# Last LayerNorm of a fused block: inverse root by Newton steps on VectorE, groups copied out of their banks, and the first chunks' products in another order

**Trace summary.** One profiled execution on the slowest core, in us unless ns is written; L12 is line 12 of the kernel. 1 busy time (PEld: TensorE's weight loads), 2 busy tenths in 40 slices (PEclk: granted clock), 3 DMA queues, 4 the chain that ended last, 5 costly groups with the idle time before them and its releaser, 6 DMA issues. The chain is left out here.

```text
span 385.6 us, 7106 instructions; the slowest of 8 cores (381.4 to 385.6 us)
## 1 busy us (share of the span) xinstructions
PE 354.7 (92%) x2758; PEld 230.1 (60%) x2758; DVE 233.7 (61%) x396; ACT 222.7 (58%) x466; POOL 102.8 (27%) x111
## 2 busy tenths in 40 slices
PE   0976979999999899999999989999999899999996
PEld 0675976225998678433354677224999688433332
DVE  3904535886678895889743824887578895611111
ACT  1544745775237954856554644876136974865662
POOL 2750000000000689999950000000000580101000
PEclk9975989999999999999999989999999999999999
DMA  7521046100000000000101005200000000000111
GB/s 193 187 60 37 1 167 146 30 2 0 3 0 0 3 1 2 0 2 0 71 3 48 26 25 120 56 0 2 2 3 0 2 1 2 0 3 0 71 49 48
DMA packets 5521, 13.15 MB, mean 34 GB/s; under 512 B 1008, under 2 KB 4336, under 8 KB 5232
## 3 DMA queue, kind: packets, MB, share of 16 engines
q1 hardware_dynamic: 5488, 12.70, 11.4%
HBM read 5.24 MB, written 3.21 MB: 22 GB/s over the span
## 5 line engine op out<-in xcount | busy, mean ns | idle before, releaser
L1285 ACT ACTIVATE big<-ps,up_b 128x448 f32<-128x448 f32 x112 | 62.5, 635 | 38.1 <-PE ps L1102 38.0
L1102 PE MATMUL ps<-u_sb,up_w 64*128 64x448 f32 x224 | 55.5, 565 | 0.1
L1514 POOL MEMSET tk<- 112x8 f32 x14 | 1.6, 112 | 181.3 <-PE ps L1029 181.3
L1117 PE MATMUL ps<-big,kept_w 128*64 128x448 f32 x224 | 47.4, 550 | 0.0
L478 DVE TENSOR_REDUCE ln_sum<-sq 112x8 f32<-112x512 f32 x42 | 28.4, 681 | 26.9 <-ACT sq L713 16.4
L1329 DVE TENSOR_SCALAR big<-ps,kept_w 128x392 f32<-128x392 f32 (+1 forms) x64 | 37.9, 635 | 10.5 <-PE ps L923 9.7
L1172 ACT ACTIVATE big<-ps,kept_w 128x392 f32<-128x392 f32 (+1 forms) x64 | 34.8, 595 | 15.2 <-PE ps L923 13.6
L1102 PEld LDWEIGHTS ps<-u_sb,up_w 64*128 64x128 f32 x224 | 20.8, 186 | 32.4 <-ACT big L1285 15.3
L923 PE MATMUL ps<-parts,l_w 32*128 32x392 f32 (+1 forms) x256 | 33.1, 550 | 0.0
L474 DVE SCALAR_TENSOR_TENSOR x<-xin,first_w,x 128x880 f32<-128x880 f32 (+4 forms) x14 | 30.9, 2208 | 0.4
L1006 PE MATMUL ps<-kv_w,flat 128*112 128x256 f32 x112 | 29.3, 383 | 1.1 <-ACT flat L1240 1.0
(11 more groups left out here) (148 smaller groups left out, 656.6 us busy)
## 6 DMA issues: line engine op xcount, KB each, us to landing
parts<-parts SPq DMA_DIRECT2D x24, 98.0 KB, 2.2
xin<-in_x_dram SPq DMA_DIRECT2D x1, 1568.0 KB, 9.3
out_dram<-ostage SPq DMA_DIRECT2D x2, 672.0 KB, 3.0
big<-in_prep_dram SPq DMA_DIRECT2D x1, 1089.0 KB, 12.7
x<-parts SPq DMA_DIRECT2D x16, 56.0 KB, 2.0
parts<-parts SPq DMA_DIRECT2D x8, 112.0 KB, 2.3
out_dram<-ostage SPq DMA_DIRECT2D x2, 448.0 KB, 2.5
out_dram<-ostage SPq DMA_DIRECT2D x4, 224.0 KB, 1.9
```

What stands on the lines that cost most here:

```text
L1102: pe.matmul(bank(UP_BANKS[job], CH), up_w[rows, u * P:(u + 1) * P], u_sb[rows, c % U_SLOTS, :], start=True, stop=True).then_inc(up_mm, 1)
L1117: mm = pe.matmul(ps[b * C:(b + 1) * C, DOWN_BANKS[c], 0:CH], wt["w_down"][:, u * C:(u + 1) * C], m_hid[:, c % 2, 2 * u + b, :], start=(u = ...
L1285: act.activation(m_hid[:, c % 2, j, :], bank(UP_BANKS[job], CH), ACT.Gelu, bias=up_b[:, j // 2:j // 2 + 1]).then_inc(gelu_out, 1)
```

**Timings so far.**

| | before |
|---|---|
| time, median of 3 runs | 387.08 us (386.51 to 387.56) |
| profiled execution: time | 387.42 us |
| profiled execution: span of the slowest core | 385.6 us (cores 381.4 to 385.6) |
| TensorE products, busy | 354.7 us, 92% |
| VectorE, busy | 233.7 us, 61% |
| ScalarE, busy | 222.7 us, 58% |
| GpSimd, busy | 102.8 us, 27% |
| mean granted TensorE clock of the slowest core | 0.973 |

**Reference program.**

```
x = depthwise_conv3x3(x) + x                       # x: 32 x 56 x 56 x 64, float32
x = x + afno(ln(x, n1), w1, b1, w2, b2)            # rfft2, block MLP, shrink, irfft2
x = ln(x, n2)
x = x + galerkin(x)                                # k, v: LayerNorm over each head; (k^T v) / N; q (k^T v) wo
x = ln(x, n3)                                      # (x - mean) * rsqrt(var + 1e-5) * g + b
x = x + gelu(x @ w_up.T + b_up) @ w_down.T + b_down   # 64 -> 512 -> 64, exact gelu
```

**Change tried.** The last LayerNorm's inverse root is computed on VectorE in two batches (groups 0 and 1, groups 2 to 6): a first guess by integer arithmetic on the bits of the number, and three Newton steps, eleven small operations in all. Squares go to a buffer with a slot for each group. ScalarE copies groups 1 to 6 out of their banks into `tk`, and VectorE scales them there. A one-element-wide GELU (`gelu_ready`) is issued on ScalarE before the squares. All seven groups of products are issued before the first transpose, and `keep_busy(3)` is gone. Chunk 0's downs go ahead of chunk 1's ups, half a chunk at a time. Chunk 1's copy of u moves from ScalarE to VectorE, and the convolution taps that VectorE computes in chunks 0 to 4 go from 1, 2, 2, 2, 1 to 0, 2, 2, 2, 2.

```diff
--- before.py
+++ after.py
@@ -65,18 +65,20 @@
 
 XT_BANK = 0
 DOWN_BANKS = (7, 6, 7, 6, 7, 0, 1)
-UP_FIRST = [7, 2, 1, 3, 4, 2, 1, 3]
-UP_LAST = [2, 3, 4, 7]
-UP_BANKS = UP_FIRST + [1 + (job + 3) % 4 for job in range(len(UP_FIRST), NCH * 2 * UC - len(UP_LAST))] + UP_LAST
+UP_FIRST = [1, 2, 3, 4, 5, 6, 1, 2]
+UP_LAST = [3, 4, 7, 2]
+UP_BANKS = UP_FIRST + [1 + (job + 2) % 4 for job in range(len(UP_FIRST), NCH * 2 * UC - len(UP_LAST))] + UP_LAST
 U_SLOTS = 3
-U_ACT = 2
-
-LN3_ORDER = (0, 2, 1, 3, 4, 5, 6)
+U_ACT = 1
+
+
+LN3_BATCHES = ((0, 2), (2, 7))
+NEWTON_STEPS = 3
 NEXT_BANKS = (5, 6)
 NEXT_DVE = NCH - 2
 STORES = ((0, 3), (3, 2), (5, 1), (6, 1))
 VALUES_DVE = tuple(range(0, KV_JOBS, 3)) + (KV_JOBS - 1,)
-NEXT_TAPS = (1, 2, 2, 2, 1, 0, 0)
+NEXT_TAPS = (0, 2, 2, 2, 2, 0, 0)
 ZW = KW * 2
 DW = 2 * ZW
 KP = (KW + 1) // 2
@@ -280,6 +282,7 @@
         big = big[:, :].rearrange("p (n u t) -> p n u t", n=2, t=CH)
         f_hid = big
         m_hid = big
+        x4_sq = big[:, 1, :, :].rearrange("p u t -> p (u t)").rearrange("p (g c) -> p g c", c=BANK)
 
         kc = big[:, 0, 0:7, :].rearrange("p a b -> p (a b)")[:, 0:6 * BANK].rearrange(
             "p (n c) -> p n c", c=BANK)
@@ -297,7 +300,8 @@
         kv_sum, kv_std = (sb("kv_" + n, [P, 2, BANK // DH]) for n in ("sum", "std"))
         tap_p = sb("tap_p", [P, (NCH - NEXT_DVE) * CH])
         kv_rstd = sb("kv_rstd", [P, 4, BANK // DH])
-        eps = sb("eps", [P, 1])
+        eps, gelu_ready = sb("eps", [P, 1]), sb("gelu_ready", [P, 1])
+        ln_half, ln_prod = sb("ln_half", [P, NT * 2]), sb("ln_prod", [P, NT * 2])
         kv_masked, kvt = sb("kv_masked", [P, P]), sb("kvt", [P, P])
         t1 = sb("t1", [P, P])
         mix = sb("mix", [P, P])
@@ -336,8 +340,8 @@
         kvt_ready, kv_chain, t1_mm, t1_out, mix_mm, mix_ready = (
             sem(n) for n in ("kvt_ready", "kv_chain", "t1_mm", "t1_out", "mix_mm", "mix_ready"))
 
-        x4_mm, ln3_sq, ln3_sum, ln3_std, ln3_rstd, ln3_out = (
-            sem(n) for n in ("x4_mm", "ln3_sq", "ln3_sum", "ln3_std", "ln3_rstd", "ln3_out"))
+        x4_mm, x4_kept, ln3_sq, ln3_sum, ln3_guess, ln3_rstd, ln3_out = (
+            sem(n) for n in ("x4_mm", "x4_kept", "ln3_sq", "ln3_sum", "ln3_guess", "ln3_rstd", "ln3_out"))
         ut_mm, u_act, u_dve, up_mm, gelu_out, down_mm, res_out, o_out = (
             sem(n) for n in ("ut_mm", "u_act", "u_dve", "up_mm", "gelu_out", "down_mm", "res_out", "o_out"))
         all_sems = range(sems[0].num, sems[-1].num + 1)
@@ -1067,7 +1071,7 @@
 
                     def u_transposes(c):
 
-                        pe.wait_ge(ln3_out, LN3_ORDER.index(c) + 1)
+                        pe.wait_ge(ln3_out, c + 1)
                         if c >= 1:
                             wait_u(pe, c - 1)
                         for s in range(4):
@@ -1082,9 +1086,7 @@
                             mm = pe.matmul(ps[0:T2, g, s * P:(s + 1) * P], x3[:, (4 * g + s) * T2:(4 * g + s + 1) * T2], mix[:, :],
                                            start=True, stop=True)
                         mm.then_inc(x4_mm, 1)
-                        if g == 4:
-                            u_transposes(0)
-                    keep_busy(3)
+                    u_transposes(0)
 
                     def up(c, jobs):
 
@@ -1093,7 +1095,7 @@
                             if UP_BANKS[job] in UP_BANKS[:job]:
                                 pe.wait_ge(gelu_out, job - UP_BANKS[:job][::-1].index(UP_BANKS[job]))
                             elif UP_BANKS[job] < NT // 4:
-                                pe.wait_ge(ln3_out, LN3_ORDER.index(UP_BANKS[job]) + 1)
+                                pe.wait_ge(x4_kept, UP_BANKS[job])
                             if job >= len(UP_BANKS) - len(UP_LAST) and UP_BANKS[job] in DOWN_BANKS:
                                 pe.wait_ge(o_out, 5)
                             if j == 0:
@@ -1110,7 +1112,8 @@
                         elif u == 0 and c == NCH - 1:
                             pe.wait_ge(gelu_out, len(UP_BANKS) - UP_BANKS[::-1].index(DOWN_BANKS[c]))
                         elif u == 0:
-                            pe.wait_ge(gelu_out, len(UP_FIRST) - UP_FIRST[::-1].index(7))
+                            if DOWN_BANKS[c] in UP_FIRST:
+                                pe.wait_ge(gelu_out, len(UP_FIRST) - UP_FIRST[::-1].index(DOWN_BANKS[c]))
                             if c >= 2:
                                 pe.wait_ge(o_out, c - 1)
                         for b in range(2):
@@ -1121,7 +1124,16 @@
                             mm.then_inc(down_mm, 1)
 
 
-                    for c in range(NCH):
+                    up(0, range(4))
+                    u_transposes(1)
+                    up(0, range(4, 8))
+                    for half in range(2):
+                        for u in (2 * half, 2 * half + 1):
+                            down(0, u)
+                        up(1, range(4 * half, 4 * half + 4))
+                        if half == 0:
+                            u_transposes(2)
+                    for c in range(2, NCH):
                         for half in range(2):
                             us = (2 * half, 2 * half + 1)
                             for u in us:
@@ -1133,7 +1145,7 @@
                             for u in us:
                                 if (c - LN1_FROM) * UC + u in range(NT // 4) and not final:
                                     ln1_product(pe, (c - LN1_FROM) * UC + u)
-                            if c >= 1:
+                            if c >= 2:
                                 for u in us:
                                     down(c - 1, u)
                     for u in range(UC):
@@ -1255,9 +1267,11 @@
                     def ln3_square(g):
 
                         act.wait_ge(x4_mm, g + 1)
-                        if g >= 2:
-                            act.wait_ge(ln3_sum, g - 1)
-                        act.activation(sq[0:T2, g % 2, :], bank(g, BANK, T2), ACT.Square, scale=C ** -0.5).then_inc(ln3_sq, 1)
+                        act.activation(x4_sq[0:T2, g, :], bank(g, BANK, T2), ACT.Square, scale=C ** -0.5).then_inc(ln3_sq, 1)
+
+                    def x4_copy(g):
+
+                        act.activation(tk[0:T2, g * BANK:(g + 1) * BANK], bank(g, BANK, T2), ACT.Copy).then_inc(x4_kept, 1)
 
                     def u_copy(c):
 
@@ -1266,17 +1280,18 @@
                         act.activation(u_sb[:, c % U_SLOTS, :], bank(XT_BANK, CH), ACT.Copy).then_inc(u_act, 1)
 
 
-                    for g in range(NT // 4 + 1):
-                        if g < NT // 4:
-                            ln3_square(g)
+                    act.activation(gelu_ready[:, :], eps[:, :], ACT.Gelu)
+                    for g in range(NT // 4):
+                        ln3_square(g)
+                        if g == NT // 4 - 1:
+                            u_copy(0)
                         if g >= 1:
-                            act.wait_ge(ln3_sum, g)
-                            deviations(act, g - 1, g, ln3_std)
-                        if g == 4:
-                            u_copy(0)
+                            x4_copy(g)
 
 
                     for c in range(NCH):
+                        if c == 1:
+                            act.wait_ge(ln3_sum, NT // 4)
                         if c >= 2:
                             act.wait_ge(down_mm, c - 1)
                         for j in range(2 * UC):
@@ -1284,8 +1299,6 @@
                             act.wait_ge(up_mm, job + 1)
                             act.activation(m_hid[:, c % 2, j, :], bank(UP_BANKS[job], CH), ACT.Gelu,
                                            bias=up_b[:, j // 2:j // 2 + 1]).then_inc(gelu_out, 1)
-                            if j == 3 and c + 1 < U_ACT:
-                                u_copy(c + 1)
                             g = (c - LN1_FROM) * UC + (j - 3) // 2
                             if not final and j % 2 == 1 and 0 <= g < NT // 4:
                                 ln1_square(act, g)
@@ -1442,16 +1455,38 @@
                     def ln3_squares_sum(g):
 
                         dve.wait_ge(ln3_sq, g + 1)
-                        squares_sum(dve, g, sq[0:T2, g % 2, :], ln3_sum)
+                        squares_sum(dve, g, x4_sq[0:T2, g, :], ln3_sum)
+
+                    def ln3_inverses(batch):
+
+
+                        first, last = LN3_BATCHES[batch]
+                        at = slice(first * 8, last * 8)
+                        half, y, prod = (a[0:T2, at] for a in (ln_half, ln_rstd, ln_prod))
+                        guesses = batch * (2 + 3 * NEWTON_STEPS - 1)
+                        dve.wait_ge(ln3_sum, last)
+                        dve.tensor_scalar(half, ln_sum[0:T2, at], EPS, -0.5, ALU.add, ALU.mult).then_inc(ln3_guess, 1)
+                        dve.wait_ge(ln3_guess, guesses + 1)
+                        dve.tensor_scalar(y.bitcast(I32), half.bitcast(I32), -0.5, float(0x5f3759df - 0x40400000),
```

(37 more changed lines are left out.)

**Forecast.** It took TensorE as the bound, behind its waits for the other engines where the change acts. 2.6 us won in the second pair plus 1.7 in the first made 4.3, 387.1 to 382.8; it said 383.2 us for small new waits, between 381.3 and 385.6.

**Effect.** The edit cost 2.0% of the run time.

| | before | after |
|---|---|---|
| time, median | 386.79 us (4 runs) | 394.52 us (4 runs, 393.95 to 395.1) |
| ratio to before | 1 | 1.0201, 95% interval 1.0171 to 1.0230 |
| span of the profiled execution | 385.6 us | 392.9 us |
| first pair: first mix product to the second pair's first mix product | 174.20 us | 183.19 us |
| second pair: first mix product to the last output | 61.03 us | 58.97 us |

The change makes the kernel 2% slower. The second pair gets 2.06 us faster and the first 8.99 us slower; with 0.33 us more ahead of the first pair's first mix product that is the difference of the spans, 7.3 us. Executions in which a die ran at a lower clock are left out of every time here; the last experiment's kernel had no other, so it is read from the cores that were not disturbed.

A forecast was written before the change was run, and what follows sets the result against it.

The forecast's parts named there:

- The second pair wins 2.6 us, as TensorE runs without holes from the first up.: Second pair, chunk 0's ups: 3.0 us of TensorE waiting goes, less some 0.4 us, so 2.6 us won.
- The table load hides ahead of the first square.: ScalarE before the squares: the GELU's table load of 1.28 us falls into idle time.
- A Newton batch costs 2.5 us.: VectorE, last LayerNorm: eleven small operations at some 0.23 us each, priced by the reciprocal, 2.5 us a batch.
- The taps end near 191.8 us, and 0.8 us is given back: First pair: later taps, about 2.9 us each, delay LayerNorm's first product, ready at 191; 1.7 us stays won.
- Sharing out the taps anew.: First pair's convolution taps on VectorE: said to start later; the new shares got no price of their own.
- The strongest way to slower: Before chunk 0: TensorE idles a microsecond, the clock falls, 5 us more in each pair, 393 us; slower had chance 0.07.

The follow-up runs named there:

- the last experiment's kernel: Kernel after, with batch 0's scratch tiles in PSUM bank 7 and group 1 scaled out of its bank: undisturbed cores' spans 388.0 to 389.3 us (after: 389.5 to 392.9).

**Why the prediction was wrong.**

The prediction said 383.2 us, 4.3 us won on the 387.1 us that it started from; measured were 394.5 us, 7.7 us lost against the 386.8 us measured for the kernel before beside it. The main cause: in the first pair VectorE became the bound of the stage. The Newton steps, eleven dependent operations a batch with their operands in SBUF, are held up by the convolution operations that GpSimd runs beside them, and they push the scaling, the convolution taps and the outputs behind them late. With the Newton steps alone undone the kernel took 385.4 us, and with GpSimd's operations cut to one element, and the Newton steps left in, 382.1 us; the same cut in the kernel before left it at 386.5 us. So it takes both, the steps and the neighbour.

- *The second pair wins 2.6 us, as TensorE runs without holes from the first up.* Right in mechanism, too large by half a microsecond: 2.06 us. The first up started 8.0 us after the first mix product before and 8.1 us after the change, as forecast, and eight up records took 1.7 us where the first eight had taken 3.6 us.
- *The table load hides ahead of the first square.* Right, and worth little: with roots and load back, the second pair was 0.27 us longer.
- *A Newton batch costs 2.5 us.* This is the step that failed. It is 2.3 us for batch 0 in the second pair, but 4.3 us in the first. The price came from a reciprocal, which the trace of the kernel before showed at 0.19 us in both pairs, and it was taken for operations of another kind in a stage with another neighbour. Batch 1 took 3.9 us in the first pair and 2.85 us in the second. The scaling out of `tk` had no price in the sum at all: five groups took 4.85 and 3.10 us, and group 1 took 1.83 and 0.68 us. That is 6.0 us of hold-up in all, 3.1 us of it in the Newton steps. With batch 0's scratch tiles in PSUM and group 1 scaled out of its bank, batch 0 took 2.35 us beside the same GpSimd work, and LayerNorm's first product started 2.2 us sooner.
- *The taps end near 191.8 us, and 0.8 us is given back* (2.6 less 0.8 leaves 1.8 us, where the sum has 1.7). The path was the right one, its length was not. The fourth output came at 200.5 us. The first tap started 24.0 us after the first mix product (before 13.0 us, and 17.4 us with GpSimd's operations cut, which is the hold-up and 0.7 us of a longer wait for TensorE), and the eight taps, taken at 2.9 us, took 3.2 us each (2.7 us with the cut). TensorE waited 3.4 us ahead of LayerNorm's first product and had come there 4.0 us later than before. The forecast had seen that the taps would end later than the product's operands were wanted; with nothing to spare in that queue, further microseconds on VectorE went on to TensorE.
- *Sharing out the taps anew.* The prediction gave it no price of its own. With the old shares the kernel took 391.4 us, so 3 us of the loss hang on it. It is not the main cause: the first pair was still 5.9 us longer than before.
- *The strongest way to slower: without fillers (products whose results nothing reads) the clock falls, 393 us.* Near in time, which is luck, and wrong as a cause. The clock did fall at the start of the feed-forward, but in the first pair alone, behind an idle time of 2.1 us that VectorE made; in the second pair, with no fillers either, 1.0 us of idle time left it at full. With fillers back the kernel took 393.1 us. The fallen clock is an effect and costs part of the loss: the ups at 157.7 us ran at a granted clock of 0.57, and LayerNorm's first product took 3.5 us, 1.9 us before.

The Trainium skill's page "SBUF — State Buffer", in its section "Who interferes with whom", says that "A DVE instruction with two SBUF inputs contends with a GpSimd instruction that reads SBUF", and that an instruction with at most one input in SBUF, outside the two-port modes, does not. The traces agree for GpSimd's additions: 1.83 and 2.00 us for operations of 0.68 and 0.20 us with two inputs in SBUF that ended with or just behind the addition, and no delay for operations of the same kind with an input in PSUM, nor for the reciprocal of the kernel before, with one input (0.19 us). The operation that took 1.52 us instead of 0.17 has one input in SBUF as well, and it was not delayed when its output went to PSUM (0.18 us); which mode it ran in no run shows.

What stays open: how the loss divides between the Newton steps and the scaling out of `tk`. The gains of the single changes do not add up (8.7 us of the first pair with the Newton steps undone, 3.1 us with the old shares of the taps, of a loss of 9.0 us), since an operation that comes earlier meets another of GpSimd's. No kernel kept the Newton steps and scaled all groups out of their banks.

**What to carry to other kernels.**

An operation's price belongs to its operands and its neighbours: before small VectorE operations with all operands in SBUF are put in a stage, look in the trace for what GpSimd runs there, and take no price from an operation of another kind. Moving scratch tiles to PSUM took the delay away for the batch that was moved (4.3 to 2.35 us). When an engine off the critical path gets work, add up its whole queue to the next thing that the bound engine waits for, at the durations of that stage. A fallen clock behind a wait is first a question of who made the wait; fillers here made the next wait longer (1.2 to 4.0 us) and brought back 1.3 us of 9.0.

**What the runs showed of the hardware.**

GpSimd's two kinds of operation did not hold VectorE up alike. Beside its additions of two tensors, Newton operations and scaling with all operands in SBUF waited to the end (1.52 us for a 0.17 us operation), but a reciprocal did not (0.19 us in the middle of an addition). Beside its multiplications by a scalar, one of batch 0's operations took 0.85 us, and the eight behind it, seven of them inside the 2.49 us of the multiplication, ran at 0.17 us. Why the two kinds differ no run shows. It also goes the other way: with GpSimd's operations cut to one element, its multiplication of one element took 2.41 us while VectorE ran its taps, and 0.28 us when it did not. So the length of such a wait depends on where in the neighbour's operation one arrives, and it changes when anything ahead moves: the fillers brought batch 1 forward, and its first operation went from 0.58 to 1.82 us.
